# Leaky relu of the scores as one ScalarE Prelu from PSUM, and another order of a step on four engines

**Profiler page.** One profiled execution on the slowest core, in us unless ns is written; L12 is line 12 of the kernel. 1 busy time (PEld: TensorE's weight loads), 2 busy tenths in 40 slices (PEclk: granted clock), 3 DMA queues, 4 the chain that ended last, 5 costly groups with the idle time before them and its releaser, 6 DMA issues.

```text
span 1612.9 us, 33335 instructions
## 1 busy us (share of the span) xinstructions
PE 1519.2 (94%) x11164; PEld 1435.5 (89%) x11164; DVE 1306.5 (81%) x4495; ACT 1065.2 (66%) x2695; POOL 643.9 (40%) x1164
## 2 busy tenths in 40 slices
PE   3699999999999999999999999999999999999985
PEld 3589999999999999999999999999999999999874
DVE  3588888888888888888888888888888888888762
ACT  2456767676676676767667667676766767676652
POOL 1234434344343444434434344443443434344331
PEclk9799999999999999999999999999999999999995
DMA  3101110110111011011011101101101110110000
GB/s 140 34 28 36 47 40 30 47 40 31 47 42 42 34 47 40 31 47 40 31 47 42 43 33 47 40 31 47 40 32 46 47 41 30 47 40 21 21 14 14
DMA packets 29258, 64.41 MB, mean 40 GB/s; under 512 B 3360, under 2 KB 11808, under 8 KB 29088
## 3 DMA queue, kind: packets, MB, share of 16 engines
q1 hardware_dynamic: 29088, 62.28, 11.2%
HBM read 45.49 MB, written 16.78 MB: 39 GB/s over the span
## 4 chain that ended last, share of the span: by engine, by line
PE 80%; DVE 11%; issue 5%; POOL 2%; ACT 1%; DMA 0%; POOLq 0%; SPq 0%; DVEq 0%; ACTq 0%
PE psum L342 21%; PE psum L344 20%; PE psum L343 20%; PE psum L376 8%; PE psum L494 4%; DVE yp L1018 3%; DVE row_sum L968 3%; PE psum L397 2%; DVE w_nmax L1058 2%; PE psum L518 1%; PE psum L339 1%; PE psum L429 1%; PE psum L528 1%; PE psum L405 1%; DVE node_w L916 1%
## 5 line engine op out<-in xcount | busy, mean ns | idle before, releaser
L342 PE MATMUL psum<-wk_hi,h0T_hi 128*128 128x256 f32 (+1 forms) x768 | 223.1, 290 | 12.7 <-DVE h0T_lo L809 12.6
L1158 POOL TENSOR_TENSOR var_eps<-moments,eps_ln 128x2 f32<-128x2 f32 x256 | 61.1, 239 | 414.9 <-DVE moments L861 414.9
L1194 POOL TENSOR_TENSOR binc<-inc_t,edge_inv 128x256 f32<-128x256 f32 x64 | 39.4, 615 | 451.6 <-DVE edge_inv L908 451.6
L344 PE MATMUL psum<-wk_hi,h0T_lo 128*128 128x256 f32 (+1 forms) x768 | 219.0, 285 | 0.0
L343 PE MATMUL psum<-wk_lo,h0T_hi 128*128 128x256 f32 (+1 forms) x768 | 218.4, 284 | 0.0
L1163 POOL TENSOR_TENSOR rstd<-var_eps,minus_half 128x2 f32<-128x2 f32 x256 | 177.9, 695 | 20.1 <-POOL var_eps L1158 0.2
L626 ACT ACTIVATE normed<-x,shift,rstd_deg 128x256 f32<-128x256 f32 x128 | 70.1, 595 | 171.4 <-DVE shift L870 171.4
L342 PEld LDWEIGHTS psum<-wk_hi,h0T_hi 128*128 128x128 f32 x768 | 147.4, 192 | 16.9 <-DVE h0T_lo L809 13.6
L626 ACT ACTIVATE normed<-x,shift,rstd 128x256 f32<-128x256 f32 x256 | 140.4, 602 | 28.2 <-DVE shift L870 28.2
L342 PE MATMUL psum<-w_hi,h3T_hi 128*128 128x256 f32 x512 | 151.4, 296 | 7.1 <-DVE zb_lo L812 4.3
L342 PE MATMUL psum<-w_hi,rT_hi 128*128 128x256 f32 x512 | 155.4, 304 | 0.0
(11 more groups left out here) (154 smaller groups left out, 5278.8 us busy)
## 6 DMA issues: line engine op xcount, KB each, us to landing
pair_in<-in_pairs SPq DMA_DIRECT2D x64, 512.0 KB, 3.6
out_x<-x SPq DMA_DIRECT2D x64, 256.0 KB, 2.0
aT_late<-in_pairs SPq DMA_DIRECT2D x64, 128.0 KB, 3.5
x<-in_w SPq DMA_DIRECT2D x2, 512.0 KB, 9.3
wk_f<-in_wk SPq DMA_DIRECT2D x1, 770.0 KB, 6.8
w_f<-in_w SPq DMA_DIRECT2D x1, 512.0 KB, 8.4
v_sb<-in_wqkv SPq DMA_DIRECT2D x1, 384.0 KB, 9.5
wv<-in_wv SPq DMA_DIRECT2D x1, 256.0 KB, 3.6
```

Source lines behind the costliest of these rows:

```text
L342: pe.matmul(dst, lh, rh, start=first, stop=False)
L344: last = pe.matmul(dst, ll, rh, start=False, stop=n == len(terms) - 1)
L1158: pool.tensor_tensor(var_eps[layer][:], moments[layer][:, :, 1], eps_ln[:], ALU.add)\
```

**Starting point.**

- time, median of 3 runs: 1614.91 us (1614.44 to 1615.03)
- time of the profiled execution: 1614.86 us
- its span in the trace: 1612.9 us
- PE, PEld busy: 94%, 89%
- DVE, ACT, POOL busy: 81%, 66%, 40%
- the same from 700 to 1000 us: PE 294.09 us, DVE 255.71, ACT 208.57, POOL 126.35
- granted TensorE clock, mean and from 100 to 1500 us: 0.984 and 1.00
- chain that ended last: PE 80%, DVE 11%, issue 5%, POOL 2%, ACT 1%

**Computes.**

```python
def _L0_gnn_ref(X, A, Wv, bv, aw, ab, Wk, bk):
    Xw = X @ Wv + bv
    sj = Xw @ aw[:d, 0]
    si = Xw @ aw[d:, 0]
    e = jax.nn.leaky_relu(sj[:, None, :] + si[:, :, None] + ab[0], negative_slope=0.2)
    alpha_matrix = A * jnp.exp(e)
    transition = alpha_matrix / (jnp.sum(alpha_matrix, axis=-1, keepdims=True) + 1e-12)
    H, Xk = 0, X
    for k in range(3):
        H = H + Xk @ Wk[k] + bk[k]
        Xk = transition @ Xk
    return relu(H)
...
h = relu(layernorm(x)); x = x + _L0_gnn_ref(h, adj, ...)   # attention, three hops
h = relu(layernorm(x)); x = x + _L1_gnn_ref(h, adj, ...)   # two hypergraph convolutions
h = relu(layernorm(x)); x = x + _L2_gnn_ref(h, adj, ...)   # softmax(sum(q k^T * adj)) * v
h = relu(layernorm(x)); x = x + _L3_gnn_ref(h, adj, ...)   # relu([x, adj x / deg] W^T)
```

**Modification.** The scores' sum and leaky relu become one ScalarE Prelu that reads PSUM, with the bias and a slope of 0.2, and the VectorE instruction between them and its tile go. VectorE now reads the scores `s_ps` out of PSUM as soon as y2 is there, and ScalarE rounds y2 after it; before, it was the other way about. The lists of all four engines are in another order. Nothing else changes.

```diff
@@ -116,7 +116,6 @@
         s_sb = sb("s_sb", [N, G, 2])
         y2_hi, y2_lo = split("y2", [N, G, D])
         y1_hi, y1_lo = split("y1", [N, G, D])
-        z = sb("z", [N, G, N])
         z_leaky = sb("z_leaky", [N, G, N])
         z_exp = sb("z_exp", [N, G, N])
         alpha = sb("alpha", [N, G, N])
@@ -233,7 +232,7 @@
         h0T_ready, h0T_hi_done, h0T_done = sem("h0T_ready"), sem("h0T_hi_done"), sem("h0T_done")
         y2_ready, y2_hi_done, y2_done = sem("y2_ready"), sem("y2_hi_done"), sem("y2_done")
         s_done = sem("s_done")
-        e_ready, z_done, leaky_done, exp_done = sem("e_ready"), sem("z_done"), sem("leaky_done"), sem("exp_done")
+        e_ready, leaky_done, exp_done = sem("e_ready"), sem("leaky_done"), sem("exp_done")
         alpha_done, row_sum_done, row_inv_done = sem("alpha_done"), sem("row_sum_done"), sem("row_inv_done")
         trans_done = sem("trans_done")
         y1_ready, y1_hi_done, y1_done = sem("y1_ready"), sem("y1_hi_done"), sem("y1_done")
@@ -559,32 +558,32 @@
                 y2(s, -1, 1)
                 output(s, 3, 1)
                 mean_k(s, 2, 0)
+                mean_k(s, 2, 1)
                 score_rows(s, -1)
-                mean_k(s, 2, 1)
+                propagate(s, 0, 0)
+                propagate(s, 0, 1)
+                weight_rows(s, 2)
                 conv2(s, 1, 0)
                 gram(s, -1)
-                weight_rows(s, 2)
                 conv2(s, 1, 1)
-                propagate(s, 0, 0)
-                propagate(s, 0, 1)
+                conv1(s, 0, 0)
                 propagate2(s, 1, 0)
+                turn_t(s, -1)
                 propagate2(s, 1, 1)
-                turn_t(s, -1)
-                turn_h0(s, -2)
-                conv1(s, 0, 0)
                 conv1(s, 0, 1)
+                turn_r(s, 0, 0)
                 y1(s, -1, 0)
                 turn_h3(s, 2)
                 y1(s, -1, 1)
                 turn_r(s, 0, 1)
-                turn_r(s, 0, 0)
+                turn_h0(s, -2)
                 zb(s, 2, 0)
                 zb(s, 2, 1)
+                turn_h2(s, 1)
                 y0(s, -1, 0)
-                turn_h2(s, 1)
                 y0(s, -1, 1)
+                qkv(s, 1, 0)
                 output(s, 2, 0)
-                qkv(s, 1, 0)
 
             prepare_l0()
             pe.wait_ge(consts, 8)
@@ -680,16 +679,16 @@
 
             def y2_part(s, k):
                 if s.on(k):
-                    act.wait_ge(y2_ready, s.n(k))
+                    act.wait_ge(s_done, s.n(k))
                     copy(y2_hi[:], y2_ps).then_inc(y2_hi_done, 1)
 
-            def score_sum(s, k):
+            def leaky_scores(s, k):
                 if s.on(k):
                     act.wait_ge(e_ready, s.n(k))
                     for g in range(G):
-                        last = nc.scalar.activation(z[:, g], e_ps[:, g], ACT.Identity,
-                                                    bias=s_sb[:, g, 1:2])
-                    last.then_inc(z_done, 1)
+                        last = nc.scalar.activation(z_leaky[:, g], e_ps[:, g], ACT.Prelu,
+                                                    bias=s_sb[:, g, 1:2], alpha=SLOPE)
+                    last.then_inc(leaky_done, 1)
 
             def score_exp(s, k):
                 if s.on(k):
@@ -774,29 +773,29 @@
 
             def step(s):
                 qkv_part(s, 2)
+                norm1(s, 0)
                 y2_part(s, -1)
+                out_relu(s, 3)
+                leaky_scores(s, -1)
+                ph_part(s, 0)
+                score_exp(s, -1)
+                weight_exp(s, 2)
                 norm0(s, -2)
-                score_sum(s, -1)
-                out_relu(s, 3)
-                score_exp(s, -1)
-                aT_part(s, 1)
-                norm1(s, 0)
-                weight_exp(s, 2)
-                ph_part(s, 0)
                 gm_part(s, -1)
                 tT_part(s, -1)
+                r_relu(s, 0, 0)
                 norm3(s, 2)
                 r_relu(s, 0, 1)
                 h3T_part(s, 2)
-                r_relu(s, 0, 0)
+                rT_part(s, 0, 0)
                 y1_part(s, -1)
+                norm2(s, 1)
                 rT_part(s, 0, 1)
-                norm2(s, 1)
-                rT_part(s, 0, 0)
+                aT_part(s, 1)
+                h2T_part(s, 1)
                 zb_part(s, 2)
-                h2T_part(s, 1)
+                r_squares(s, 0)
                 h0T_part(s, -2)
-                r_squares(s, 0)
 
             prepare_l0()
             steps(act, step, {-1: prepare_bias, 1: prepare_l1})
@@ -938,19 +937,14 @@
 
             def scores(s, k):
                 if s.on(k):
-                    dve.wait_ge(y2_hi_done, s.n(k))
+                    dve.wait_ge(y2_ready, s.n(k))
                     dve.tensor_scalar(s_sb[:], s_ps, s_const[:, 0:1], None, ALU.add)\
                        .then_inc(s_done, 1)
 
             def y2_rest(s, k):
                 if s.on(k):
+                    dve.wait_ge(y2_hi_done, s.n(k))
                     rest(y2_lo[:], y2_ps, y2_hi[:]).then_inc(y2_done, 1)
-
-            def leaky(s, k):
-                if s.on(k):
-                    dve.wait_ge(z_done, s.n(k))
-                    dve.scalar_tensor_tensor(out=z_leaky[:], in0=z[:], scalar=SLOPE, in1=z[:],
-                                             op0=ALU.mult, op1=ALU.max).then_inc(leaky_done, 1)
 
             def alphas(s, k):
                 if s.on(k):
@@ -1098,41 +1092,40 @@
                     last.then_inc(zb_done, 1)
 
             def step(s):
+                stats1(s, 0)
                 h0T_rest(s, -1)
-                stats1(s, 0)
                 incidence(s, -1)
                 norm_shift(s, -2, 0)
+                norm_shift(s, 0, 1)
+                edge_sizes(s, -1)
+                scores(s, -1)
                 stats0(s, -3)
-                scores(s, -1)
-                edge_sizes(s, -1)
+                weights(s, 2)
+                degrees(s, 2)
                 y2_rest(s, -1)
-                weights(s, 2)
-                leaky(s, -1)
-                norm_shift(s, 0, 1)
-                degrees(s, 2)
+                weight_max(s, 2)
+                ph_rest(s, 0)
                 alphas(s, -1)
-                weight_max(s, 2)
                 row_sums(s, -1)
+                softmax(s, 2)
                 node_sizes(s, -1)
+                sum3(s, 2)
                 yp_whole(s, 1)
-                softmax(s, 2)
-                sum3(s, 2)
-                ph_rest(s, 0)
                 stats3(s, 2)
+                r_scaled(s, 0, 0)
                 tT_rest(s, -1)
                 sum2(s, 1)
                 norm_shift(s, 2, 3)
-                r_scaled(s, 0, 0)
                 r_scaled(s, 0, 1)
                 stats2(s, 1)
                 h3T_rest(s, 2)
+                norm_shift(s, 1, 2)
+                rT_rest(s, 0, 0)
                 y1_rest(s, -1)
-                norm_shift(s, 1, 2)
                 rT_rest(s, 0, 1)
                 aT_rest(s, 1)
-                rT_rest(s, 0, 0)
+                h2T_rest(s, 1)
                 zb_rest(s, 2)
-                h2T_rest(s, 1)
                 sum1(s, -1)
 
             steps(dve, step, {-2: prepare_l0, -1: prepare_bias, 1: prepare_l1})
@@ -1221,18 +1214,18 @@
                         .then_inc(x4_done, 1)
 
             def step(s):
+                r_inverse_std(s, 1)
+                inverse_std(s, 0, 1)
                 scaled_incidence(s, -1)
-                inverse_std(s, 0, 1)
-                r_inverse_std(s, 1)
                 sum4(s, 3)
                 transition(s, -1)
                 inverse_std(s, 2, 3)
                 times_degree(s, 2)
+                r_mean(s, 0, 1)
                 inverse_std(s, 1, 2)
                 residual1(s, 0)
+                r_mean(s, 0, 0)
                 inverse_std(s, -3, 0)
-                r_mean(s, 0, 1)
-                r_mean(s, 0, 0)
 
             steps(pool, step, {})
 
```

**Effect.** Change in run time: -1.5%.

The kernel after takes 1590.95 us (1590.68 to 1591.46) against 1614.68 us for the kernel before beside it: a ratio of 0.9854, 95% interval 0.9837 to 0.9871, so 23.7 us or 1.5% faster. The profiled execution's span is 1589.7 us (before: 1612.9).

The account below looks back on a forecast made before the run. TensorE, busy nearly all through 64 steady steps, was taken to set the time. Waits really lost, 32 to 38 us, less some 10 us given back, made net about 26 us less: 1589 us, 1572 to 1612 in 8 of 10 cases.

Parts of the forecast that it names:

- yp ends late: Before layer 1's second propagation: VectorE's yp takes 0.88 us and ends after TensorE has run out of other work.
- Two waits come back in every step, yp and ph_lo: TensorE's weight loads lost 40.1 us on yp over 64 steps and 16.6 us on ph_lo before conv1.
- a weight load's wait is not all lost time: On TensorE: waits sum to at most 0.89 us a step, 57 us, but the matmul pipeline hides part.
- 0.5 to 0.6 us a step is really lost there: TensorE's waits for yp and ph_lo: the part taken as really lost, 32 to 38 us in all.
- 0.15 us a step is given back, because yp ends late and the hand-overs are tighter: Some 10 us returned: yp a little late behind softmax and sum3 on VectorE, and tighter hand-overs at the step's end.
- The leaky relu was not what TensorE waited for, it only gives VectorE slack: On VectorE: the leaky relu, 0.43 us a step, disappears without itself shortening any TensorE wait.
- the sum: TensorE's steady steps: 32 to 38 us really lost, some 10 us given back, net about 26 us less.
- The risk named, that TensorE would wait for h0T_lo at the hand-over to y2: h0T_lo, behind VectorE's statistics and ScalarE's squares, misses y2 by 1 us a step: near 1640 us; slower had 0.12.

**Why the prediction was right in time, and where its steps missed.**

The forecast was 1589 us, in a range of 1572 to 1612; the kernel took 1590.95 us.

**The main cause: TensorE gets work to do while yp is made, and VectorE is short enough ahead of yp.** Before, TensorE's matmuls sat idle 22.6 us in 51 steps waiting for yp, VectorE's input to layer 1's second propagation; after, in the same window, they don't wait for it. With only conv1's first half put back behind that propagation in the new kernel, they waited 69.4 us in 47 steps and the kernel took 1718.2 us. With the new order but the leaky relu left on VectorE it took 1609.3 or 1628.6 us, by the place of that instruction. Neither half of the change wins much alone: the Prelu in the old order gave 1612.9 us. Together they took the time from 1614.7 to 1591.0 us, 23.7 us less.

**What made yp late before, and what no run isolates.** The forecast took it as given that yp ends late. In the profile before, GpSimd's 1.30 us sum and the 128x2 row_sum on VectorE, five instructions ahead of yp, stand like this:

```profile
813.71 1.30 POOL L1220 TENSOR_TENSOR x<-x_relu,x 128x512 f32<-128x512 f32 x1
```

```profile
814.18 0.85 DVE L968 TENSOR_SCALAR row_sum<-row_sum 128x2 f32<-128x2 f32 x1
```

Both end together (815.01 and 815.03); row_sum takes 801 ns in the mean of 64, and 169 in the kernel after, where GpSimd's sum is over before row_sum comes. The 0.68 us that it lost is more than the 0.42 us for which the matmuls sat idle before yp in that step. So a rival stands beside the main cause: another GpSimd list alone might have removed the matmuls' wait in the old order. No run tried it, and none undid by itself the move of the first propagation, the new ScalarE or GpSimd list, or the earlier reading of the scores. What is shown is that in the new order, with softmax and sum3 ahead of yp, conv1's first half is needed in front of it.

**"Two waits come back in every step, yp and ph_lo": right for the weight loads.** Their wait for ph_lo fell from 16.6 us to 1.1. But the matmuls themselves had sat idle for ph_lo only 0.2 us from 200 to 1400 us, so what that wait cost is not shown. The matmuls' wait for yp went. The forecast's view that a weight load's wait is not all lost time was right: the step became 0.27 us shorter and the matmuls' idle time fell by 0.28 us a step, while the weight loads' waits stayed at about 0.87 us a step.

**"0.5 to 0.6 us a step is really lost there": of the right size, as far as one run can tell.** The kernel after with GpSimd's two additions of the residual moved has no idle matmuls from 200 to 1400 us, and from the first yp to the last it takes 1449.6 us against 1487.0 before: 37.4 us over 63 steps, 0.59 us each.

**"0.15 us a step is given back, because yp ends late and the hand-overs are tighter": wrong in size and place.** 0.33 us a step was given back (1470.1 - 1449.6 = 20.5 us over 63 steps), and one instruction of two columns stands for it. VectorE's shift of layer 2 is now issued while GpSimd's 1.29 us addition runs and takes 0.99 us for 0.15; ScalarE's norm and TensorE's turn of layer 2 wait behind it. With GpSimd's two additions moved about 1.1 us later, behind two other parts of its list, the shift took 0.15 us, the wait for the norm was gone and the kernel took 1568.2 us. Here is what the forecast had not read from the profile before: there the same kind of stretch was already to be seen, in aT_lo, with a mean of 1115 ns where 415 ns is its time undisturbed and nobody waited for it, and in row_sum, on the way to yp. The new order changed which VectorE instruction meets GpSimd. The Trainium skill, "SBUF — State Buffer", section "SBUF: two separate sides", says that VectorE and GpSimd take a shared port pair as an exclusive lock: against a GpSimd instruction that reads SBUF, a VectorE instruction with two SBUF inputs that starts second blocks until GpSimd's is over. The trace agrees here: the shift ends at 811.74 us and GpSimd's addition at 811.73. It does not agree everywhere: before, the leaky relu, whose two inputs are one SBUF tile, took 0.43 us in the middle of a 0.69 us power of 128x2 on GpSimd, which reads SBUF too.

**"The leaky relu was not what TensorE waited for, it only gives VectorE slack": right in the old order, wrong in the new.** Taking it away gave 1.4 us in the old order (1612.9 against 1614.4 beside it). There row_sum still ended with GpSimd's sum, so yp came no sooner. In the new order VectorE runs from the rest of y2 to yp almost without a gap, and the same removal was worth 18.3 us, or 37.7 us where the instruction met GpSimd's sum. Slack was read from the old order for a step that runs in another.

**What made up for the miss was luck.** The give-back was about 10 us larger than forecast (20.5 for 10). Against it, 6.3 us came from the filling and draining of the pipeline, which the sum had left out: 3.6 us before the first yp, 2.7 behind the last. And 37.4 us was there where the middle of the forecast's 32 to 38 us is 35. So 37.4 - 20.5 + 6.3 = 23.2 us of span stands beside a forecast of about 26: the time was close because misses of opposite sign came near to cancelling.

**The risk named, that TensorE would wait for h0T_lo at the hand-over to y2, did not come.** Its slack fell from 1.58 to 0.64 us, and TensorE did not wait for it in the steady part.

**What to carry to other kernels.**

When one engine is all but full, list what it waits for in a steady step and ask of each which of its own work could stand in front; then walk the producer's list as well, since an instruction that is slack in the old order can be the critical one in the new. Compare the period of a step first, for neither kind of wait gives it alone. From before to after, the weight loads' waits stayed the same while the step became 0.27 us shorter. From after to the kernel with the additions moved, the step became 0.33 us shorter, the weight loads' waits 0.35 us and the matmuls' idle time only 0.17 us. And look for instructions far longer than their shape asks for: in the kernel after, a 128x2 operation of 0.99 us was worth 22.7 us when GpSimd's additions were moved out of its way.

**What the runs showed of the hardware.**

A VectorE instruction with two SBUF inputs that is issued while a GpSimd addition of 128x512 (1.28 to 1.30 us) runs waits for it and ends with it or up to 0.3 us behind it: 0.99 us for 0.15 (shift), 0.94 for 0.42 (leaky relu), 1.18 for 0.41 (aT_lo). The 128x2 row_sum, a TENSOR_SCALAR with one SBUF input, did the same: 0.85 us for 0.17. During a GpSimd multiply of 128x256 w_soft took 0.61 us for 0.16. Moving either side takes the stretch away or hands it to the next such instruction. Not touched were instructions with one input in PSUM, as the rest of y1 with 0.68 us beside the same additions, and a 128x2 RECIPROCAL from SBUF, with 0.17 us inside a 0.61 us multiply on GpSimd. A Prelu of 128x128 that reads PSUM, with a bias, cost ScalarE what the Identity had cost, 357 ns in the old order and 371 against 373 in the new, and with it the whole execution still has one table load, of 1283 ns.
